# Second attention and its maxima on the whole array, the first maxima moved into the first phase, an unread product behind each

**Profile.** The page is one execution under the profiler, slowest core; times in us unless marked ns, Lnnn a source line. Parts: engine busy times, 40 slices in busy tenths (PEclk is TensorE's granted clock), DMA queues, the critical chain, the costliest instruction groups (busy, mean ns, idle before and its releaser), DMA issues.

```text
span 759.2 us, 9999 instructions
## 1 busy us (share of the span) xinstructions
PE 640.0 (84%) x3206; PEld 306.3 (40%) x3206; DVE 400.4 (53%) x949; ACT 264.0 (35%) x389; POOL 116.8 (15%) x174
## 2 busy tenths in 40 slices
PE   3779888986742899999999999997634799999988
PEld 1455655664430133333333333224522444444446
DVE  1677876664751966656565665201668922222223
ACT  1331443332300055554555545553201432222211
POOL 1631433123422000000000000001320200000021
PEclk9889999998965555555555555555556999999999
DMA  7252324440113211111111111210000002211101
GB/s 260 82 213 80 117 87 121 141 141 22 49 58 85 47 28 29 28 29 43 42 29 27 28 28 29 78 42 0 1 0 0 0 1 71 105 58 58 58 1 56
DMA packets 31013, 45.05 MB, mean 59 GB/s; under 512 B 3064, under 2 KB 27264, under 8 KB 29824
## 3 DMA queue, kind: packets, MB, share of 16 engines
q1 hardware_dynamic: 30256, 40.76, 17.1%
q10 hardware_dynamic: 720, 3.83, 1.4%
HBM read 35.26 MB, written 9.12 MB: 58 GB/s over the span
## 4 chain that ended last, share of the span: by engine, by line
PE 53%; issue 22%; DVE 15%; DMA 3%; ACT 2%; POOL 2%; SPq 1%; DVEq 0%; POOLq 0%; ACTq 0%
PE PS L1689 17%; PE PS L1654 8%; PE PS L1474 6%; PE PS L1674 6%; PE PS L1439 4%; PE PS L1699 2%; DVE low L1200 2%; PE PS L1901 2%; DMA high<-in_mask_head_dram 2%; DVE high L975 2%; ACT low L708 1%; PE PS L1459 1%; PE PS L1816 1%; PE PS L1519 1%; SPq L447 1%
## 5 line engine op out<-in xcount | busy, mean ns | idle before, releaser
L1200 DVE TENSOR_REDUCE low<-PS 128x1 f32<-128x400 f32 x256 | 132.2, 566 | 77.4 <-PE PS L1654 77.3
L810 ACT ACTIVATE high<-PS 100x1024 f32<-100x1024 f32 x128 | 127.2, 1023 | 82.2 <-PE PS L1674 82.1
L1689 PE MATMUL PS<-high 100*32 100x256 f32 x1024 | 137.3, 633 | 0.9 <-ACT low L800 0.6
L1654 PE MATMUL PS<-high 49*128 49x400 bf16 x256 | 119.9, 522 | 14.7 <-DMA high<-mask_rows 12.6
L1674 PE MATMUL PS<-high 52*128 52x256 bf16 x512 | 111.3, 410 | 1.0 <-DMA high<-low 1.0
L1654 PEld LDWEIGHTS PS<-high 49*128 49x128 bf16 x256 | 29.9, 118 | 112.6 <-DVE low L1200 76.0
L1383 DVE TENSOR_TENSOR high<-PS,high 128x512 f32<-128x512 f32 x40 | 27.7, 692 | 77.2 <-PE PS L1860 77.2
L1439 PE MATMUL PS<-low 128*128 128x512 f32 (+1 forms) x128 | 55.2, 579 | 7.2 <-DVE flag L1077 5.8
L1474 PE MATMUL PS<-low 128*128 128x256 f32 (+1 forms) x208 | 55.5, 427 | 0.9 <-issue 0.9
L1689 PEld LDWEIGHTS PS<-high 100*32 100x32 f32 x1024 | 26.7, 140 | 54.6 <-issue 47.5
L873 ACT ACTIVATE high<-PS 128x512 f32<-128x512 f32 x40 | 23.9, 597 | 69.3 <-PE PS L1856 69.2
(11 more groups left out here) (209 smaller groups left out, 752.8 us busy)
## 6 DMA issues: line engine op xcount, KB each, us to landing
low<-in_experts_dram SPq DMA_DIRECT2D x8, 1080.0 KB, 5.0
low<-in_ctx_tiles_dram SPq DMA_DIRECT2D x8, 832.0 KB, 5.7
low<-in_ctx_cols_dram SPq DMA_DIRECT2D x8, 800.5 KB, 5.6
high<-k_parts SPq DMA_DIRECT2D x32, 150.0 KB
high<-q_parts SPq DMA_DIRECT2D x32, 96.0 KB
high<-in_mask_head_dram ACTq DMA_DIRECT2D x1, 2400.0 KB, 12.9
k_parts<-high SPq DMA_DIRECT2D x8, 300.0 KB, 5.5
k_parts<-high SPq DMA_DIRECT2D x8, 200.0 KB, 5.3
```

The lines of the kernel that those rows point to most:

```text
L810: nc.scalar.activation(probs8[0:TP, h % 8, :], ST[h % 2][0:TP, :], ACT.Exp).then_inc(P_ready, 1)
L1200: nc.vector.tensor_reduce(nm[p][:, at:at + 1], ring.bank(k)[:, 0:TAIL], AX.X, ALU.max, negate=True).then_inc(ring_drained, 1)
L1654: nc.tensor.matmul(claim(ring)[:, 0:TAIL], qaug[p][64 * r:64 * r + RM, pair, 128 * q:128 * q + 128], kaug[p][64 * r:64 * r + RM, pair, :], ...
L1689: last = nc.tensor.matmul(PV[32 * j:32 * j + 32, :], vaug[p][:, t, h, :], probs8[0:TP, slot, at:at + S], start=t == 0, stop=t == 3)
```

**Starting point.**

| what | before |
| --- | --- |
| median of three runs | 760.06 us |
| the profiled execution, its span | 760.97 us, 759.2 us |
| PE busy | 640.0 us (84%) |
| DVE busy | 400.4 us (53%) |
| ACT busy | 264.0 us (35%) |
| mean granted clock of TensorE | 0.734 |

**Reference program.**

```python
x = x + jnp.tanh(g_xattn[0]) * _L0_xattn_ref(_layernorm(x), ctx_1024, L0_xattn_W, L0_xattn_b)
x = x + jnp.tanh(g_ffn[0]) * _L0_ffn_ref(_layernorm(x), L0_ffn_packed_weight, L0_ffn_weight_scale, L0_ffn_bias)
x = x + jnp.tanh(g_xattn[1]) * _L1_xattn_ref(_layernorm(x), ctx_1024, ctx_1024, mask_Bx1xSxS2_bk1, w_q, b_q, ...)
x = x + jnp.tanh(g_ffn[1]) * _L1_ffn_ref(_layernorm(x), router_w, w0_kernel, w1_kernel, wo_kernel)

def _L1_xattn_ref(q, k, v, mask, ...):      # 16 heads of 8
    scores = jnp.einsum('bhqd,bhkd->bhqk', qh, kh) / jnp.sqrt(8.)
    attn = jax.nn.softmax(jnp.where(mask, -1e9, scores), axis=-1)
    out = jnp.einsum('bhqk,bhkd->bhqd', attn, vh)
```

**Patch.** Every score product of the second attention now takes both heads of a pair: the query operand has two sides, each with the rows of the other head set to zero by GpSimd, so that a maximum's product has 125 rows, and two products of 512 columns and 128 rows replace four of 256 columns and 52 rows. The three parts of the maximum lie in the last three rows and come by three DMAs instead of six. The operands of batches 0 and 1 are loaded ahead of the last two rounds of the first phase, the flag is set within the last round, and the last two rounds' tail is written out with the 32 maxima of batch 0 spread through it. Behind each of these 32 products stands a product of 512 columns and 128 rows whose result nobody reads.

```diff
--- before
+++ after
@@ buffers: 128-row query operand with two sides, max parts in rows 125 to 127
-    RA = RM + 3
+    RN = 125
-        qaug = [two.take([128, HP, S], bf16) for p in range(2)]
+        qaug = [two.take([128, HP, 2, S], bf16) for p in range(2)]
+        qaug_sides = [w.rearrange("p (h r s) -> p h r s", h=HP, r=2) for w in qaug_words]
@@ ring of the ramp
+        class Ramp:
+            def __init__(self):
+                self.k = 0
+            def take(self):
+                self.k += 1
+                return self.k - 1, self.k - 1
+            def bank(self, k):
+                return bank[k % 3] if k <= QT * H else bank[(k - QT * H - 1) % 2]
+            def behind(self, k):
+                return 2 if k <= QT * H + 2 else 1
@@ sync: save_queries one round later, loads of batches 0 and 1 before the last two rounds
+            sp.wait_ge(maskrow_saved, 16)
+            sp.wait_ge(consts2_ready, 6)
+            for p in range(2):
+                sp.wait_ge(k_saved[p], 48)
+                sp.wait_ge(q_saved[p], 48)
+                load_aug(p, p, 0)
+                load_aug(p, p, 1)
             round_(B - 2, 0, True, True, True, True, False)
             round_(B - 1, 1, True, True, True, False, False)
-            save_queries(B - 2, 0)
-            save_queries(B - 1, 1)
-            sp.wait_ge(maskrow_saved, 16)
+            for b in range(B - 3, B):
+                save_queries(b, b % 2)
+            load_max(0, 0)
...
             def load_max(n, p):
                 sp.wait_ge(nm_ready, n + 1)
-                for r in range(2):
-                    for c in range(3):
-                        row = 64 * r + RM + c
-                        sp.dma_start(qaug[p][row:row + 1, :, :], nmpart[p][HP * r:HP * r + HP, c, :]).then_inc(nm_loaded[p], 16)
+                for c in range(3):
+                    row = RN + c
+                    sp.dma_start(qaug[p][row:row + 1, :, :, :].rearrange("p h r s -> p (h r) s"),
+                                 nmpart[p][:, c, :]).then_inc(nm_loaded[p], 16)
@@ gpsimd, in rounds 1 to 4: the rows of the other head of a pair are zero
+            def blank_queries(p):
+                order.link(nc.gpsimd.memset(qaug_words[p], ONES))
+                nc.gpsimd.affine_select(out=qaug_sides[p][:, :, 0, :], in_=qaug_sides[p][:, :, 0, :], compare_op=ALU.is_ge, fill=0.0,
+                                        base=RM - 1, pattern=[[0, HP], [0, S // 2]], channel_multiplier=-1)
...
@@ vector, after round_(B - 1): set_flag is now inside that round
+            drain_rest(B - 1, 1, B, 0)
+            units(2)
+            drain_xq(B - 2)
+            units(1)
+            linear(B - 2)
+            moments_c(B - 2)
...
+            drain_xnC(B - 1)
+            units(QT * H - 15)
+            split_max(ramp, 0)
+            for u in range(EARLY):
+                maximum2(ramp, 1, u)
@@ tensor
-            pe.wait_ge(bad_ready, 1)
-            pe.wait_ge(projT_ready, B)
-            nc.tensor.matmul(M_ps[0:1, 0:3], ones_col[:, :], bad[:, :], start=True, stop=True).then_inc(bad_filled, 1)
-            pe.wait_ge(flag_ready, 1)
-            for b in range(B - 1, B + 3):
-                round_(b, b % 2)
+            round_(B - 1, 1)
...
+            def scores2(ring, n, p, u):
+                if u % H == 0:
+                    pe.wait_ge(aug_loaded[u // H][p], half(n, p, 96, 96))
+                pair, q, r = u // 4, u // 2 % QT, u % 2
+                nc.tensor.matmul(claim(ring)[:, 0:TAIL], qaug[p][0:RN, pair, r, 128 * q:128 * q + 128],
+                                 kaug[p][0:RN, pair, :], start=True, stop=True).then_inc(ring_filled, 1)
...
+            def units(n):
+                for _ in range(n):
+                    scores2(ramp, 0, 0, ramp.k)
+                    nc.tensor.matmul(bank[3], identb[:, :], kflat[0][:, 0:512], start=True, stop=True)
+            queries(B - 3)
+            pe.wait_ge(consts2_ready, 6)
+            transposes(B - 1, 1, B, 0)
+            units(2)
+            quantised_T(B - 2)
+            product(B - 1, 1, 0, KT // 2)
+            units(1)
+            linear(B - 2)
+            product(B - 1, 1, KT // 2, KT)
+            units(2)
+            back_O(B - 1)
...
+            queries(B - 1)
+            units(QT * H - 17)
+            maxT(ramp, 0)
+            for u in range(EARLY):
+                scores2(ramp, 1, 1, u)
...
                     for n in range(2):
                         key = pair * TAIL + TP * (2 * (h % 2) + n)
-                        for r in range(2):
-                            rows = slice(64 * r, 64 * r + RA)
-                            last = nc.tensor.matmul(ST[h % 2][:, 512 * r + S * n:512 * r + S * n + S], kflat[p][rows, key:key + LW],
-                                                    qaug[p][rows, pair, :], start=True, stop=True)
+                        last = nc.tensor.matmul(ST[h % 2][:, 2 * S * n:2 * S * n + 2 * S], kflat[p][:, key:key + LW],
+                                                qaug[p][:, pair, :, :].rearrange("p r s -> p (r s)"), start=True, stop=True)
                     last.then_inc(ST_filled, 1)
```

More of the change, by code:

```diff
@@ L140, in take @@
                 return v
-        low, high = sb("low", [128, 14400]), sb("high", [128, 29000])
+        low, high = sb("low", [128, 14400]), sb("high", [128, 29200])
         one = Carver(low)
@@ L167, in build @@
         probs8 = two.take([128, 8, 4 * S])
+        vaug = [two.take([TP, 4, H, 32]) for p in range(2)]
         two.at = max(two.at, at_mask + (NT * (T0 - 1) + 3) // 4 + (NT * (TAIL + 1) + 3) // 4 + NT * TAIL // 2 + 8)
@@ L170, in build @@
         kaug = [k[:, 0:HP * TAIL].rearrange("p (h k) -> p h k", h=HP) for k in kflat]
-        qaug = [two.take([128, HP, S], bf16) for p in range(2)]
+        qaug = [two.take([128, HP, 2, S], bf16) for p in range(2)]
         kaug_words = [k.bitcast(fp32) for k in kflat]
-        qaug_words = [q.rearrange("p h s -> p (h s)").bitcast(fp32) for q in qaug]
-        vaug = [two.take([TP, 4, H, 32]) for p in range(2)]
+        qaug_words = [q.rearrange("p h r s -> p (h r s)").bitcast(fp32) for q in qaug]
+        qaug_sides = [w.rearrange("p (h r s) -> p h r s", h=HP, r=2) for w in qaug_words]
         vall = two.take([TP, B, 4 * D])
@@ L344, in __init__ @@
                 if isinstance(b, int):
-                    self.base = (0 if b < 0 else RAMP if b == 0 else RAMP + (QT * H + 3) * b - 2 if b < B - 1 else
+                    self.base = (RAMP if b == 0 else RAMP + (QT * H + 3) * b - 2 if b < B - 1 else
                                  RAMP + (QT * H + 3) * (B - 1) - 2 - EARLY)
@@ L356, in bank, with behind @@
                 return RING[(k + self.off) % 3]
+            def behind(self, k):
+                return 1 if k < 2 else 2
+        class Ramp:
[6 more added lines that the diff above has]
+                return bank[k % 3] if k <= QT * H else bank[(k - QT * H - 1) % 2]
+            def behind(self, k):
+                return 2 if k <= QT * H + 2 else 1
         def two_before(e, c):
@@ L394, in of_parts, with round_ @@
                 return t[b, :, :, :] if isinstance(b, int) else t[ds(b, 1), :, :, :].rearrange("a c g k -> (a c) g k")
-            def round_(b, p, cur, prev, prev2, tiles, cols):
+            def round_(b, p, cur, prev, prev3, tiles, cols):
                 if tiles:
@@ L399, in round_ @@
                     load_tiles(b + 1, 1 - p)
-                if prev2:
-                    save_queries(b - 2, p)
+                if prev3:
+                    save_queries(b - 3, 1 - p)
                 if cols:
@@ L406, in round_, with load_aug, load_max @@
                     save_keys(b, p)
+            def load_aug(m, p, c):
+                pairs, loaded = slice(4 * c, 4 * c + 4), aug_loaded[c][p]
+                row = maskrow_dram[m:m + 1, :] if isinstance(m, int) else maskrow_dram[ds(m, 1), :]
+                for r in range(2):
+                    lo = 64 * r
+                    sp.dma_start(qaug[p][lo:lo + RS, pairs, r, :],
+                                 of_parts(q_dram, m).rearrange("(h r d) g q -> r (d g) h q", d=DH, r=2)[r, :, pairs, :]).then_inc(loaded, 16)
+                    sp.dma_start(kaug[p][lo:lo + RS, pairs, :],
+                                 of_parts(k_dram, m).rearrange("(h r d) g q -> r (d g) h q", d=DH, r=2)[r, :, pairs, :]).then_inc(loaded, 16)
+                    sp.dma_start(kaug[p][lo + RS:lo + RM, pairs, :],
+                                 row.unsqueeze(1).to_broadcast([1, HP // 2, TAIL])).then_inc(loaded, 16)
+            def load_max(n, p):
+                sp.wait_ge(nm_ready, n + 1)
+                for c in range(3):
+                    row = RN + c
+                    sp.dma_start(qaug[p][row:row + 1, :, :, :].rearrange("p h r s -> p (h r) s"),
+                                 nmpart[p][:, c, :]).then_inc(nm_loaded[p], 16)
             load_cols(0, 0)
@@ L416, in _ @@
```

(128 more changed lines are left out.)

**Estimate beforehand.** The prediction took TensorE at the low clock to bound the second attention, and the ramp before it as the second gain: 760 - 95 - 15 = 650, plus perhaps 5 for low-clock stretches, gives 655 us, range 630 to 720.

**Effect.** New time over old: 0.9148, so faster.

The changed kernel takes 692.72 us, median of four runs (691.8 to 695.28), against 758.55 us before (753.08 to 760.48): a ratio of 0.9148, 95% interval 0.9092 to 0.9204. The profiled execution took 692.85 us, its span is 691.1 us, and the mean granted clock is 0.916 instead of 0.734.

A forecast was written before the change was run, and what follows sets the result against it.

The forecast's parts named there:

- the unfilled rows of the array: Second attention: score products filling only 52 or 49 of 128 rows, not idleness, were held responsible for the 0.50 clock.
- The step that failed: Second attention: at 2.4 GHz TensorE's 60 us become 30, others bound it at 0.63: 257 to 162 us, gain about 95.
- a clock that swings: Alternative case for the granted clock, neither raised as forecast nor 0.50 throughout: about 700 us; no separate chance given.
- The work ahead of the scores (the ramp): Before the second attention's scores: earlier loads and about half the maxima filling idle tail time, about 15 us net gain.
- its slower case: Clock stays 0.50 while maxima and unread products hold up the first phase more than the ramp saves: 768 us; slower 0.03.
- The unread products: Behind each first maximum, a full product to raise the clock on the way in, about 0.43 us each at low clock.
- some stretches run at the low clock: Stretches at the low clock, where TensorE waits for VectorE, were to add perhaps 5 us.
- the way to a slower kernel: Low clock together with maxima and unread products delaying the first phase beyond the ramp's saving: 768 us; slower 0.03.

**Why the prediction was right in direction and range, and too high in its gain.**

The prediction was 655 us with a range of 630 to 720; the change took the kernel from 758.55 to 692.72 us. The forecast gain was 105 us, the measured one 66.

The main cause of the gain is the clock of the second attention, which went from 0.50 to 1.00, and the main cause of its size is that the score products, nearly half of a step of the loop before, did not become shorter: 0.87 us a step before and after (a step holds one head's scores, two maxima and eight products with the values). The value products went from 1.01 to 0.58 us, so that a step takes 1.45 us instead of 1.88 and the stage 199.8 us instead of 257.9.

On the clock, the prediction held the unfilled rows of the array, not idleness, responsible for the 0.50, and expected 1.00 with full rows. The clock there did become 1.00, from about 264 us on. With the score products alone put back on 49 and 52 rows, in pairs, and the rest of the change kept, the clock was 0.50 from 260 to 400 us and the kernel took 753.51 us instead of 692.72. Being busy was not enough to raise the clock: before, TensorE was busy all 60 of 60 us at 0.50. Two limits: in the run on half rows the clock was 1.00 for two short stretches all the same, so full rows raised it and kept it here, but are not shown to be the only way. And going back to half rows also brought back the pairs and, in the loop, products of 256 instead of 512 columns; which of these features keeps the clock low is not separated.

The step that failed was that TensorE's 60 us would become 30, so that VectorE would bound the stage at 0.63 of its time, 162 us. The stage took 199.8 us, and TensorE was still busy 57.76 of 60. That the change keeps the streamed columns is true, and misleading: before, two products on different halves of the array streamed at the same time, and on full rows they go one after the other. The cost is shown by two comparisons. The kernel before, with both heads of a pair put on the same half, took 850.17 us instead of the 756.91 of the kernel before run beside it, and its score products 1.63 us a step instead of 0.87, at the same clock of 0.50. And in a stretch at 1.00 of the run with the score products put back on half rows, pairs took 0.49 us a step where full rows take 0.87. So the score products gained the doubled clock and lost the doubled use of the array. The Trainium skill, "TensorEngine Tiling (Array Packing)", section "Key Properties" under "Tiling Modes", says that tiles work independently and can run matmuls in parallel. The trace agrees, with products on the two halves starting together at 401.38 us in the kernel before.

The measured time lies inside the range, and near the 700 us that the prediction gave for a clock that swings. The second is chance: the clock did not swing in the loop, it was 1.00 from about 264 us to the end of the stage.

The work ahead of the scores (the ramp) was put at a gain of 15 us; the scores begin 8.6 us earlier, at 258.92 instead of 267.55. This term was mis-sized, above all because the first phase became longer, which the prediction had only in its slower case. The last query product of that phase starts at 241.41 instead of 230.10 us, and from there to the scores it is 17.5 us instead of 37.5. At 98 us, before any maximum, the first phase was already 10.1 us behind: GpSimd now fills and blanks the query operands beside it, and VectorE's operation on two columns that took 0.48 us took 2.21 and ended with GpSimd's memset. The sum of the prediction had no term for this work. That it is the cause is read from the trace; no run took it out. The unread products cost about 2 us more: without them the scores begin at 256.67 us.

The unread products, which the prediction counted on to raise the clock on the way in, were not needed: without them the kernel took 692.79 us. With them the clock is 1.00 at the end of the first maxima, but in the ten maxima after them TensorE waits for VectorE, and the loop begins at 0.50 with them or without. The clock is 1.00 within some 3 to 5 us of the loop's start in both. That some stretches run at the low clock was in the prediction, and the one at the start of the loop, about 5 us, was found.

Of the way to a slower kernel, the low clock together with a held-up first phase, the second part came about and the first did not. Even with both, in the run with the score products back on half rows and the unread products kept, the kernel was no slower than before, 753.51 against 756.91 us.

**What to carry to other kernels.**

Before products are widened to more rows for the sake of the clock, look in the timeline whether products on different rows start at the same time: here they did, widening them cost what the clock brought, and only the other products on TensorE gained. Take the gain from one step of the loop, product by product, and not from the halved busy time of the engine. A product added to raise the clock pays only if the clock still stands when the work that needs it begins, and here that work ran at 1.00 as soon without it. And work that a change adds on another engine, like the blanking on GpSimd here, belongs in the sum: look at what runs beside it.

**What the runs showed of the hardware that was not expected.**

A TensorE that is busy 100 of 100 us can stay at 0.50, as it did with all score products on the same half of the array. Products on half rows can run at 1.00: in the run with the pairs put back, the stretch from about 409 to 422 us did, after two groups of full-row transposes, with undisturbed steps of 1.07 us and eight steps at 1.34 us on average, where the undisturbed step on full rows takes 1.45. It ended just after a wait of 1.51 us for a DMA. The same transposes stand in every batch, and for 140 us before, the clock was 0.50 all the same; why it rose there, and whether such a loop could be held at 1.00, was not tried.

A small VectorE operation can last until a GpSimd memset beside it ends. Besides the one that ended at 61.52 us with a memset that ended at 61.50, an operation on two columns took 2.53 us twice and ended at 93.99 and 146.03 us, where a memset of 1.81 us ended at 93.97 and 146.01.
